# Cumulated decays in gated linear attention: the decay as a repeated weight, the triangle streamed

**Trace summary.** How to read it: one execution, slowest core, us unless ns; L and a number is a source line. 1 busy time by engine, 2 the same in 40 slices (tenths; PEclk the granted TensorE clock), 3 DMA queues, 4 the chain that set the end, 5 groups by cost and what they waited for, 6 DMA issues and landing times. The chain is left out here.

```text
span 1327.6 us, 22312 instructions
## 1 busy us (share of the span) xinstructions
PE 1127.0 (85%) x7009; PEld 1010.4 (76%) x7009; DVE 928.0 (70%) x1847; ACT 675.1 (51%) x1124; POOL 525.5 (40%) x530
## 2 busy tenths in 40 slices
PE   4899799999995389989989988769997999999930
PEld 4888699888995267777777777668986998889930
DVE  5799756665563677987987976777995666666517
ACT  3353366666672155455555456333443666666610
POOL 3200336766763333243243232232004377777520
PEclk9599899999998599999999999956998999999975
DMA  6100236566661300000000000031003465666529
GB/s 226 64 1 17 74 123 201 190 189 195 201 187 64 128 32 33 32 0 32 32 0 32 0 1 1 1 114 46 1 16 92 142 201 190 193 202 190 171 73 351
DMA packets 88136, 133.90 MB, mean 101 GB/s; under 512 B 9060, under 2 KB 57096, under 8 KB 88072
## 3 DMA queue, kind: packets, MB, share of 16 engines
q1 hardware_dynamic: 68256, 87.84, 20.1%
q0 software_dynamic: 14976, 40.91, 9.7%
q10 hardware_dynamic: 4840, 4.36, 1.0%
HBM read 100.05 MB, written 33.03 MB: 100 GB/s over the span
## 5 line engine op out<-in xcount | busy, mean ns | idle before, releaser
L371 POOL DMA_INDIRECT ffn_rows_in<-xn_rows,slot_tokens x156 | 176.3, 1130 | 255.5 <-issue 246.7
L873 PE MATMUL ffn_out_ps<-ffn_w_hi,ffn_h_hi 128*128 128x256 f32 x880 | 254.0, 289 | 7.8 <-DVE ffn_w_lo L243 7.7
L873 PE MATMUL ffn_out_ps<-ffn_w_lo,ffn_h_hi 128*128 128x256 f32 x880 | 250.1, 284 | 0.0
L873 PE MATMUL ffn_out_ps<-ffn_w_hi,ffn_h_lo 128*128 128x256 f32 x880 | 250.0, 284 | 0.0
L379 POOL DMA_INDIRECT slot_y<-ffn_rows_out,slot_outs x156 | 166.2, 1066 | 155.6 <-DVE ffn_rows_out L596 117.2
L491 ACT ACTIVATE ffn_h_hi<-ffn_h 128x512 fp32r<-128x512 f32 (+1 forms) x248 | 139.5, 585 | 126.7 <-PE ffn_out_ps L873 126.6
L565 DVE TENSOR_TENSOR ffn_h_lo<-ffn_h,ffn_h_hi 128x512 fp32r<-128x512 f32 (+1 forms) x248 | 148.1, 627 | 74.0 <-ACT ffn_h_hi L491 73.5
L873 PEld LDWEIGHTS ffn_out_ps<-ffn_w_hi,ffn_h_hi 128*128 128x128 f32 x880 | 169.9, 193 | 11.0 <-DVE ffn_w_lo L243 8.7
L873 PEld LDWEIGHTS ffn_out_ps<-ffn_w_lo,ffn_h_hi 128*128 128x128 f32 x880 | 170.1, 193 | 0.6
L873 PEld LDWEIGHTS ffn_out_ps<-ffn_w_hi,ffn_h_lo 128*128 128x128 f32 x880 | 169.9, 193 | 0.0
L482 ACT ACTIVATE ffn_h<-ffn_hid_ps,job_b 128x512 f32<-128x512 f32 (+1 forms) x184 | 112.2, 622 | 84.9 <-PE ffn_hid_ps L860 72.6
(11 more groups left out here) (285 smaller groups left out, 2667.6 us busy)
## 6 DMA issues: line engine op xcount, KB each, us to landing
ffn_w_in<-in_rw SPq DMA_DIRECT2D x92, 512.0 KB, 3.6
xn_rows<-ffn_early SPq DMA_DIRECT2D x16, 512.0 KB, 2.9
attn_expert_out<-slot_y SPq DMA_DIRECT2D x8, 1024.0 KB, 5.6
ffn_combine_got<-slot_y SPq DMA_DIRECT2D x8, 1024.0 KB, 9.8
ffn_b_in<-in_rb SPq DMA_DIRECT2D x46, 128.0 KB, 4.0
x<-in_x SPq DMA_DIRECT2D x4, 1024.0 KB, 6.9
out_x<-x ACTq DMA_DIRECT2D x8, 512.0 KB, 9.1
ffn_rows_in<-xn_rows,slot_tokens POOLq DMA_INDIRECT x156, 3.4
```

The source lines that it names most:

```text
L371: pool.indirect_dma_start(rows_in[j.at][:, t, :], None, dram["xn_rows"], bass.IndirectOffsetOnAxis(ap=k.slot_tokens[:, j.cols + t:j.cols + ...
L873: last = pe.matmul(out_ps[:, t // 2, (t % 2) * D:(t % 2 + 1) * D], h[:, c, t * P:(t + 1) * P], w2[:, c, :], start=(c == 0 and n == 0 and t ...
```

**Old kernel.**

| what | value |
|---|---|
| time, median of 3 runs | 1331.56 us (1330.09 to 1334.05) |
| the profiled execution: own time, span | 1329.31 us, 1327.6 us |
| busy, PE / DVE / ACT / POOL | 1127.0 / 928.0 / 675.1 / 525.5 us |
| first and last cumulation matmul (start) | 473.3 us, 842.9 us |
| PE waits for DVE `attn_oT_lo` (620 to 900 us) | 13.5 us, 12 times |
| PE waits for DVE `attn_o_gated` (620 to 900 us) | 11.3 us, 12 times |
| PE waits for ACT `attn_q_pad` (620 to 900 us) | 3.4 us, 4 times |

**Computes.**

```python
gk = jax.nn.log_sigmoid(x @ Wgk + bgk) / GLN       # one decay per token and head, 4 heads
gc = jnp.cumsum(g, axis=-1)                         # cumulated within a chunk
dec = gc[..., :, None] - gc[..., None, :]
A = einsum('bhntd,bhnsd->bhnts', q, k) * where(mask, exp(where(mask, dec, 0.0)), 0.0)
o = A @ v + (q * exp(gc)) @ S                       # S: the state of the chunks before
S = exp(gt) * S + (k * exp(gt - gc)).T @ v          # gt: the last gc of the chunk
```

**Patch.** The steps and the matrix of ones go. TensorE now takes the decay of one head, a single column repeated 128 times by a zero step, as weights, and streams the triangle `upto_hi`: per head two products of 128 columns (the high and the low part of the decay), eight a tile. The low part becomes `F32R` too. GpSimd's `spread` goes, and the waits on `steps_done` become waits on `decay_done` and `cum_done`.

```diff
-        steps_hi, steps_lo = sb("steps_hi", [P, 2, NH, P], F32R), sb("steps_lo", [P, 2, NH, P], F32R)
-        decay_hi, decay_lo = sb("decay_hi", [P, GT, NH], F32R), sb("decay_lo", [P, GT, NH])
-        ones_hi = sb("ones_hi", [P, P], F32R)
+        decay_hi, decay_lo = sb("decay_hi", [P, GT, NH], F32R), sb("decay_lo", [P, GT, NH], F32R)
+        upto_hi = sb("upto_hi", [P, P], F32R)
...
-            def spread(b, c):
-                n = GT * b + c
-                if c == 0:
-                    pool.wait_ge(decay_done, b + 1)
-                if before(b, c, 2):
-                    pool.wait_ge(cum_done, n - 1)
-                for steps, part in ((steps_hi, decay_hi[:, c, :].bitcast(F32)), (steps_lo, decay_lo[:, c, :])):
-                    last = pool.tensor_tensor(steps[:, c % 2, :, :], upto[:, :].unsqueeze(1).to_broadcast([P, NH, P]),
-                                              part.unsqueeze(2).to_broadcast([P, NH, P]), ALU.mult)
-                last.then_inc(steps_done, 1)
-
...
-                if c == 0:
-                    spread(b, 0)
-                if c < GT - 1:
-                    spread(b, c + 1)
...
-            pool.tensor_copy(ones_hi[:, :], k.ones[:, :]).then_inc(ones_done, 1)
+            pool.tensor_copy(upto_hi[:, :], upto[:, :]).then_inc(upto_done, 1)
...
                 if before(b, 0, 1):
-                    dve.wait_ge(steps_done, GT * b)
+                    dve.wait_ge(cum_done, GT * b)
...
-                pe.wait_ge(steps_done, n + 1)
+                if c == 0:
+                    pe.wait_ge(decay_done, b + 1)
                 product(k_ps[:, COL:COL + NH], [(upto[:, :], decay[:, c, :])])
                 if c:
                     pe.wait_ge(cum_copied, n)
-                product(cum_ps[:, :], [(ones_hi[:, :], steps[:, c % 2, :, :].rearrange("p h t -> p (h t)"))
-                                       for steps in (steps_hi, steps_lo)]).then_inc(cum_done, 1)
+                for h in range(NH):
+                    last = product(cum_ps[:, h * P:(h + 1) * P],
+                                   [(part[:, c, h:h + 1].to_broadcast([P, P]), upto_hi[:, :]) for part in (decay_hi, decay_lo)])
+                last.then_inc(cum_done, 1)
```

More of the change, by code:

```diff
@@ L1081, in attention @@
         w_in_in = [sem("qk_w_in"), sem("vg_w_in")]
-        ones_done, wo_hi_done, wo_ready, vg_w_ready = sem("ones_done"), sem("wo_hi_done"), sem("wo_ready"), sem("vg_w_ready")
+        upto_done, wo_hi_done, wo_ready, vg_w_ready = sem("upto_done"), sem("wo_hi_done"), sem("wo_ready"), sem("vg_w_ready")
         loaded, w_hi_done, w_ready = sem("loaded"), sem("w_hi_done"), sem("w_ready")
@@ L1091, in attention @@
         qk_done, qk_copied = sem("qk_done"), sem("qk_copied")
-        steps_done, k_done, score_done, cum_done, v_done, g_done = (
-            sem("steps_done"), sem("k_done"), sem("score_done"), sem("cum_done"), sem("v_done"), sem("g_done"))
+        k_done, score_done, cum_done, v_done, g_done = (
+            sem("k_done"), sem("score_done"), sem("cum_done"), sem("v_done"), sem("g_done"))
         cum_copied, cum_exp_done, col_copied, gap_done, gap_exp_done = (
@@ L1687, in _ @@
             pe.wait_ge(const_ready, 2)
-            pe.wait_ge(ones_done, 1)
+            pe.wait_ge(upto_done, 1)
             schedule(pe, slot, drain)
```

**Predicted.** It took no engine to fill the attention stage alone, with VectorE's delays reaching the path through TensorE's waits. The sum was 1331.6 - 10 (VectorE's stall) + 5 (narrow products), about 1326 us, range 1313 to 1343.

**Outcome.** New time over old: 0.9893, so faster.

The kernel after takes 1318.3 us (median of 4 runs, 1316.4 to 1319.75), beside 1331.77 us for the kernel before (median of 4). The ratio is 0.9893, with a 95% interval from 0.9876 to 0.9909: 14 us faster, where 5.6 were predicted. Its profiled execution took 1317.4 us.

A forecast was written before the change was run, and what follows sets the result against it.

The forecast's parts named there:

- 10 us of gain: Attention stage: two thirds of the about 15 us VectorE gets back was expected to reach the end.
- 5 us of price: TensorE's cumulation in the attention stage: eight narrow products cost 11 us over 32 tiles, about half hidden by waits, 5 net.
- TensorE would not be served earlier by leaving the steps out: Attention stage: TensorE is not seen waiting for GpSimd's stepped products, so their 2.1 us a tile is no gain by itself.
- the steps hold VectorE up: Attention stage: the gated product lasts 1.53 us during GpSimd's steps, averaging 1050 ns against 680 for the same shape.
- VectorE would get back about 15 us: VectorE in the attention stage: 11.5 us of gated-product stall and a few more from the key gap, about 15 us.
- two thirds of it, 10 us, would reach the end: Attention stage: of VectorE's about 15 us, 10 us shorten the kernel, as VectorE's delays reach the path.
- The stall of the gated product: VectorE, attention stage: 31 gated products lose 0.37 us each, 11.5 us in all.
- a few more: VectorE, attention stage: the key gap, at 0.81 us in the shown tile, loses a few more us; no figure given.
- the narrow products would go at 0.11 us each and cost about 5 us net: TensorE's cumulation: eight 128-column products take 0.88 us, 0.34 more a tile, 11 us over 32 tiles, 5 net.
- narrow products of the rounded type might fall to the plain float pace: TensorE's cumulation, rival: 0.22 us each, 39 us in all, some 20 staying, 1341 us; chance of slower by over 0.3%: 0.30.

**Why the gain was larger than predicted.**

The cause of the measured gain is that GpSimd's stepped products no longer stall VectorE. With the steps left out and nothing else of the change made, the kernel was 20.4 us faster than before (ratio 0.9847, interval 0.9817 to 0.9877). With all the steps kept and those of two tiles in four only moved to another time, it was 17.2 us faster (0.9871, 0.9849 to 0.9894). With the narrow products and the steps both in, it was 4 us slower (1.003, 1.0017 to 1.0044). The prediction had this mechanism, and put 10 us of gain against 5 us of price; the gain was some 20 us and the price 4 to 6, which leaves 14 to 16 us, where 14 were measured.

- That TensorE would not be served earlier by leaving the steps out, since it was not seen waiting for them: right. With steps that TensorE neither reads nor waits for, the two intervals between tiles that the change shortens were as long as before it, 10.23 and 10.66 us.
- That the steps hold VectorE up: right, and the steps' reads of SBUF are what does it. With memsets of nearly the same length in their place, the gated product kept 690 ns on average and the kernel took 1319.6 us, as the kernel after. The Trainium skill says this in "SBUF — State Buffer", section "Who interferes with whom": a VectorE instruction with two SBUF inputs contends with a GpSimd instruction that reads SBUF, and not with one that only writes it. The traces agree in both halves: the gated product takes 1062 ns on average in the kernel with narrow and stepped products, 690 ns in the one with memsets.
- That VectorE would get back about 15 us and two thirds of it, 10 us, would reach the end: this is the step that failed, in the size of both terms. VectorE got back 21.9 us by its busy time. The stall of the gated product was priced right (11.5 us forecast, 11.1 found between 500 and 860 us). That of the key gap was not multiplied out: it was called "a few more", some 3.5 us in the sum, and was 9.1 us, 0.65 us in each of 14 stalled tiles of 29 (the mean fell from 476 to 163 ns).
- And 20.4 us reached the end (16.4 to 24.4 by the interval), not 10. The prediction gave no working for its two thirds; it argued from the stage as a whole, in which no engine is full, and took the tiles of a batch to be about 10.3 us apart. They are 10.23, 10.66, 12.73 and 15.95 us apart. The two short slots (a slot is the time from one tile to the next), where the stall falls, are another matter: VectorE is busy there for 9.94 of 10.23 us and 10.37 of 10.66, so each microsecond on it is one of the slot. A stalled tile loses 0.84 us in the gated product (1.53 against 0.69) and 0.65 in the key gap (0.81 against 0.16), 1.49 together; with the steps alone left out, those two slots became shorter by 1.44 and 1.49 us, and the others did not change.
- That the narrow products would go at 0.11 us each and cost about 5 us net: right. They start 0.11 us apart, 0.39 us more a tile (0.34 forecast), 12.5 us over 32 tiles, of which 4 to 6 us reach the end: 4.0 us between narrow and wide products where the steps are made (2.3 to 5.9 by the interval), 6.1 by the ratios where they are not (0.9893 and 0.9847, each uncertain by 2 us or more). The rest falls into TensorE's waits: where no steps are made, it waits 9.6 us for the gated output with the wide products, and 4.1 with the narrow ones (480 to 880 us). Nor does the price fall on all slots alike: where no steps are made, the narrow products lengthen the second slot of a batch by 0.18, the third by 0.16 and the fourth by 0.24 us, and the first not at all; where the steps are made, the fourth alone, by 0.36. The Trainium skill gives two figures for this in "TensorE: Matmul & The Clock Gate": about 81 ns a product of 128 columns in a stream of loads and products (section "Back-to-back issue gap"), and columns / 1.2 for a weight load, an estimate of 107 ns for 128 columns (section "LDWEIGHTS (loading the stationary operand)"). For these float products the trace, with 0.11 us from one to the next, lies at the second.
- That narrow products of the rounded type might fall to the plain float pace, 0.22 us each, which would have made 1341 us: did not happen; they went at 0.11 us.

**What to carry to other kernels.**

When operations of the same shape differ in their mean time, lay the trace of GpSimd beside that of VectorE: a stall for SBUF was counted as busy time here, and no view of waits showed it. Where GpSimd must read SBUF, start it when VectorE reads PSUM or one operand; that alone gave 17.2 us here, without giving TensorE more to do. And take the discount on a gain from the slot in which it falls: there VectorE was 97% busy, where it was at 70% over the span, and nearly the whole gain came through: 20.4 us at the end for the 22 us that VectorE got back.

**What the runs showed of the hardware that was not expected.**

- A short operation is held up nearly as long as a long one: a key gap of four elements a partition took 0.81 us instead of 0.16, because it had to sit out the rest of a stepped product. It lost 0.65 us by it, the gated product of 512 elements 0.84.
- The stall goes both ways: the second stepped product lasted 1.49 us instead of 1.04 when the gated product ran in its first part.
- Weights read with a zero step, one column repeated 128 times, load as any others: 191 to 192 ns a load at the least and in the median, as for the matrix of ones before (192 ns).
